# First attention: score tiles that continue the sum of the tile two back, and projections in a bank of their own

**Profile.** How to read it: one execution, slowest core, us unless ns; L and a number is a source line. 1 busy time by engine, 2 the same in 40 slices (tenths; PEclk the granted TensorE clock), 3 DMA queues, 4 the chain that set the end, 5 groups by cost and what they waited for, 6 DMA issues and landing times. The chain is left out here.

```text
span 3431.4 us, 56550 instructions
## 1 busy us (share of the span) xinstructions
PE 3121.3 (91%) x23432; PEld 1183.2 (34%) x23432; DVE 2434.6 (71%) x2957; ACT 1754.1 (51%) x1849; POOL 2068.2 (60%) x968
## 2 busy tenths in 40 slices
PE   2599999999999999999999999999597799999947
PEld 1233433333333343333333334333354133233324
DVE  6567777677667777777766776774435888888758
ACT  3144444444444444444445444445443488888833
POOL 0087798788888779878788877899520111111021
PEclk7799999999999999999999999999698699999969
DMA  1000000000000000000000000000210100000000
GB/s 59 0 5 1 1 7 1 1 1 7 1 1 7 1 1 7 1 1 1 7 1 1 3 1 1 1 1 1 66 30 11 42 9 6 6 9 6 4 1 25
DMA packets 24547, 28.92 MB, mean 8 GB/s; under 512 B 6431, under 2 KB 21216, under 8 KB 24290
## 3 DMA queue, kind: packets, MB, share of 16 engines
q1 hardware_dynamic: 24290, 25.30, 2.6%
HBM read 17.42 MB, written 2.10 MB: 6 GB/s over the span
## 5 line engine op out<-in xcount | busy, mean ns | idle before, releaser
L393 POOL TENSOR_TENSOR a_acc_p<-a_acc_p,a_prob 128x1024 f32<-128x1024 f32 x704 | 1716.4, 2438 | 356.8 <-ACT a_prob L451 285.0
L451 ACT ACTIVATE a_prob<-slot,a_mask_bias 128x1024 f32<-128x1024 f32 x928 | 989.1, 1110 | 926.4 <-PE slot L668 924.1
L485 DVE TENSOR_REDUCE a_part_max<-wide 128x2 f32<-128x1024 f32 x896 | 1091.5, 1218 | 493.3 <-PE wide L649 485.6
L683 PE MATMUL bank<-a_prob,a_val 128*64 128x512 f32 x3712 | 895.5, 604 | 0.2 <-ACT a_prob L451 0.2
L961 ACT ACTIVATE a_prob<-slot,a_mask_bias 128x1024 f32<-128x1024 f32 x416 | 455.1, 1115 | 65.5 <-PE slot L1119 51.9
L649 PE MATMUL wide<-a_k_hi,a_q_hi 64*128 64x512 f16 (+1 forms) x2048 | 359.6, 363 | 62.8 <-DVE a_part_max L485 57.9
L683 PEld LDWEIGHTS bank<-a_prob,a_val 128*64 128x64 f32 x3712 | 226.4, 136 | 435.0 <-issue 320.7
L668 PE MATMUL slot<-a_q_hi,a_k_hi 64*128 64x512 f16 x1856 | 353.3, 377 | 9.0 <-DVE a_k_lo L476 4.8
L1003 DVE TENSOR_REDUCE a_part_max<-wide 128x1 f32<-128x512 f32 x514 | 333.4, 683 | 36.9 <-PE wide L1107 20.1
L668 PE MATMUL slot<-a_q_lo,a_k_hi 64*128 64x512 f16 x1856 | 352.8, 377 | 0.0
L668 PE MATMUL slot<-a_shift,a_ones 64*128 64x512 f16 x1856 | 352.6, 377 | 0.0
(11 more groups left out here) (326 smaller groups left out, 3259.3 us busy)
## 6 DMA issues: line engine op xcount, KB each, us to landing
a_w_staged<-in_w SPq DMA_DIRECT2D x8, 384.0 KB, 3.2
x_res<-in_x SPq DMA_DIRECT2D x1, 2048.0 KB, 8.8
a_q_op<-a_hi SPq DMA_DIRECT2D x128, 16.0 KB, 1.8
out_x<-x_res SPq DMA_DIRECT2D x16, 128.0 KB
a_k_op<-mid_k_hi SPq DMA_DIRECT2D x32, 52.0 KB, 2.2
mid_context<-in_ctxt SPq DMA_DIRECT2D x1, 1601.0 KB, 6.6
mid_w_staged<-in_w1a SPq DMA_DIRECT2D x4, 385.0 KB, 3.6
ctx_rows<-in_ctx SPq DMA_DIRECT2D x1, 1536.0 KB
```

The source lines that it names most:

```text
L393: nc.gpsimd.tensor_tensor(acc, before, prob[:, k % R, :], ALU.add).then_inc(added_p, 1)
L451: nc.scalar.activation(prob[:, k % R, :], slot[:, :], ACT.Exp, bias=mbias[:, t:t + 1]).then_inc(probs_ready, 1)
L485: nc.vector.reduce_max(part_max[:, w % 2, :, j, c], pairs, AX.X).then_inc(max_used, 1)
L683: ins = nc.tensor.matmul(av[r, :], val[g % 2][:, t, r], prob[:, k % R, h * QB:(h + 1) * QB], start=(t == 0), stop=(t == NT - 1), tile_posi ...
```

**Old kernel.**

- time, median of 3 runs: 3434.55 us (3433.53 to 3437.57)
- profiled execution: own time, span: 3433.15 us, 3431.4 us
- TensorE busy, whole span: 3121.3 us (91%)
- TensorE, VectorE, ScalarE, GpSimd busy, 1000 to 1500 us: 492.7, 362.0, 240.1, 418.7 us
- granted TensorE clock, 1000 to 1500 us: 1.00
- TensorE waiting for a maximum reduction (L485), 300 to 2200 us (27 units): 14.2 us, 35 times
- TensorE waiting for a projection's low part (L476), 300 to 2200 us: 7.0 us, 31 times

**Reference program.**

```python
x = x + tanh(g_xattn[0]) * attention(ctx, layer_norm(x), mask, ...)

q = ln_lat @ Wq
k, v = split(concatenate([xn, ln_lat], axis=1) @ Wkv, 2, axis=-1)
weight = einsum('bhld,bhnd->bhln', q * scale, k * scale)
weight = where(full_mask, weight, neg)
out = einsum('bhln,bhnd->bhld', softmax(weight, axis=-1), v) @ Wout
```

**Patch.** Neighbouring keys are replaced by differences. Tiles 0 and 1 of a unit are computed as before, the shift product included. Every later tile starts from what its slot holds, the scores of the tile two back, and adds (key minus the key 256 rows earlier) by query; there is no shift product in it. The difference is made in full precision from a copy of the projected keys and split into a high and a low part; the maxima still use the plain high keys. Projections go one chunk at a time to the `side` bank, which the denominators, outputs and transposed maxima also use, at other tiles than before; the first group's go to halves of the slots. The staged weights are scaled in place, and their split is issued at tile 0 of a group's first unit, not at tile 4.

```diff
-        self.turns = [(0, 11), (0, 21), (1, 11), (1, 21), (2, 5), (2, 11), (2, 21), (3, 5), (3, 11), (3, 21)]
+        turns = [(0, 7), (0, 23), (0, 27), (1, 1), (1, 5), (1, 7), (1, 23), (1, 27), (2, 1), (2, 3), (2, 5), (2, 7),
+                 (2, 23), (2, 27), (3, 1), (3, 3), (3, 5), (3, 7), (3, 23), (3, 27)]
+        self.apart = 2
...
+        kd = [sb(f"k_step_hi{n}", [P, a.keys], FP16) for n in range(2)]
+        y, dy = sb("k_full", [P, 2, AHEAD + 512]), sb("k_step", [P, 2, 512])
...
+        def job_bank(g, i):
+            return m.slot[i // 2 % 2][:, i % 2 * QB:(i % 2 + 1) * QB] if g == 0 else side
...
-                    if u == 0 and t == 4 and g + 1 < a.groups:
+                    if u == 0 and t == 0 and g + 1 < a.groups:
                         split(g + 1)
...
+                n = key_chunk(i)
+                if n is not None:
+                    if n:
+                        act.wait_ge(lo_done, kq(g, i - 1))
+                    if n + 1 < a.nk:
+                        nc.scalar.activation(y[:, (n + 1) % 2, 0:AHEAD], src[:, w - AHEAD:w], ACT.Copy, scale=1.0 / WSCALE)
+                    nc.scalar.activation(y[:, n % 2, AHEAD:AHEAD + w], src[:, 0:w], ACT.Copy, scale=1.0 / WSCALE).then_inc(y_done, 1)
+                nc.scalar.activation(hi, src[:, 0:w], ACT.Copy, scale=(a.q_scale if n is None else 1.0) / WSCALE).then_inc(hi_done, 1)
+
+            def step_high(g, i):
...
+                nc.scalar.activation(kd[g % 2][:, at + s0:at + w], dy[:, n % 2, s0:w], ACT.Copy).then_inc(step_hi, 1)
...
+                nc.vector.scalar_tensor_tensor(dy[:, n % 2, s0:w], src[:, s0:w], 1.0 / WSCALE, y[:, n % 2, s0:w],
+                                               ALU.mult, ALU.subtract).then_inc(lo_done, 1)
+
+            def step_low(g, i):
...
+                nc.vector.tensor_tensor(kl[g % 2][:, at + s0:at + w], dy[:, n % 2, s0:w], kd[g % 2][:, at + s0:at + w],
+                                        ALU.subtract).then_inc(step_lo, 1)
...
                     if n < S:
                         pair(n)
+                    if k - 1 in a.job_at and a.job_at[k - 1][1] < a.nkq:
+                        project(*a.job_at[k - 1])
...
-                terms = [(kh[p], qh[p]), (kh[p], ql[p]), (kl[p], qh[p]), (None, None)]
+                whole = t < a.apart
+                k_hi = kh if whole else kd
+                terms = [(k_hi[p], qh[p]), (k_hi[p], ql[p]), (kl[p], qh[p])] + ([(None, None)] if whole else [])
...
+                        ins = nc.tensor.matmul(score_bank(w, t, h), left, right, start=(whole and n == 0), stop=(n == len(terms) - 1),
+                                               tile_position=(h * HALF, 0), skip_group_check=True)
```

More of the change, by code:

```diff
@@ L254, in __init__ @@
         self.nk, self.nkq, self.nv = len(self.kchunks), len(self.kchunks) + NU, len(self.vgroups)
-        self.kq_turns, self.v_turns = self.nkq // 2, self.nv // 2
-        self.turns = [(0, 11), (0, 21), (1, 11), (1, 21), (2, 5), (2, 11), (2, 21), (3, 5), (3, 11), (3, 21)]
+        self.jobs = self.nkq + self.nv
+        turns = [(0, 7), (0, 23), (0, 27), (1, 1), (1, 5), (1, 7), (1, 23), (1, 27), (2, 1), (2, 3), (2, 5), (2, 7),
+                 (2, 23), (2, 27), (3, 1), (3, 3), (3, 5), (3, 7), (3, 23), (3, 27)]
+        self.job_at = {((g - 1) * NU + u) * self.nt + t: (g, i) for g in range(1, self.groups) for i, (u, t) in enumerate(turns)}
+        self.apart = 2
         self.sums_at, self.invert_at, self.pieces, self.divide_at, self.out_at = 9, 12, 4, 16, (17, 19)
@@ L265, in stage_latent @@
     NT, NL, R, S = a.nt, a.nl, a.ring, a.steps
-    assert a.nkq == 12 and a.nv == 8 and len(a.turns) == a.kq_turns + a.v_turns
+    assert a.nkq == 12 and a.nv == 8 and len(a.job_at) == (a.groups - 1) * a.jobs and NT % 2
+    AHEAD = a.apart * P
     with Semaphores(nc, "a0") as sem, ExitStack() as ctx:
@@ L273, in stage_latent @@
         w_hi, w_lo = sb("w_hi", [P, 3 * DC * P], FP16), sb("w_lo", [P, 3 * DC * P], FP16)
-        w16, wscale = sb("w_scaled", [P, 3 * DC * P]), sb("w_scale", [P, 1])
+        wscale = sb("w_scale", [P, 1])
         wo = [sb(f"wo{n}", [P, D]) for n in range(2)]
@@ L299, in stage_latent @@
         proj_done, hi_done, lo_done = sem("proj_done"), sem("hi_done"), sem("lo_done")
+        y_done, step_hi, step_lo = sem("k_full_done"), sem("k_step_hi"), sem("k_step_lo")
         masks_ready, zeroed_rows, replaced, v_done = sem("masks_ready"), sem("zeroed_rows"), sem("replaced"), sem("v_done")
@@ L309, in stage_latent, with keys @@
         adds_v, adds_p = len(a.dve_tiles) - 1, len(a.pool_tiles) - 1
-        def proj_turn(u, t):
-            return a.turns.index((u, t)) if (u, t) in a.turns else None
         def kq(g, c):
-            return 12 * g + c + 1
+            return a.nkq * g + c + 1
+        def keys(g, n):
+            return a.nk * g + n + 1
         def vals(g, v):
-            return 8 * g + v + 1
-        order = [("proj", 0, i) for i in range(a.kq_turns + a.v_turns)]
+            return a.nv * g + v + 1
@@ L321, in stage_latent @@
+        side_uses = [("turn", 0)]
         for w in range(a.units):
             for t in range(NT):
[L323 to L336, removed]
@@ L338, in half @@
-        def half(what, z):
-            return m.slot[slot_of[what]][:, z * QB:(z + 1) * QB]
+                if w and t == a.sums_at:
+                    side_uses.append(("sums", w - 1))
+                if w and t in a.out_at:
+                    side_uses.append(("out", w - 1, a.out_at.index(t)))
+                if t == a.turn_at and w + 1 < a.units:
+                    side_uses.append(("turn", w + 1))
+                if w * NT + t in a.job_at:
+                    side_uses.append(("proj", *a.job_at[w * NT + t]))
@@ new lines, in stage_latent, with job_read, side_read @@
+        side_uses += [("sums", a.units - 1), ("out", a.units - 1, 0), ("out", a.units - 1, 1)]
+        side_before = dict(zip(side_uses[1:], side_uses))
+        def job_read(g, i):
+            if i < a.nkq:
+                return [(hi_done, kq(g, i)), (lo_done, kq(g, i))]
+            return [(v_done, vals(g, i - a.nkq))]
+        def side_read(what):
+            if what[0] == "turn":
+                return [(shift_ready, what[1] + 1)]
+            if what[0] == "sums":
+                return [(att_ready, what[1] + 1)]
+            if what[0] == "out":
+                return [(res_added, 2 * what[1] + what[2] + 1)]
+            return job_read(*what[1:])
@@ L341, in key_chunk, with score_bank @@
+        def score_bank(w, t, h):
+            return m.slot[(w * NT + t) % 2][:, h * QB:(h + 1) * QB]
+        def job_bank(g, i):
+            return m.slot[i // 2 % 2][:, i % 2 * QB:(i % 2 + 1) * QB] if g == 0 else side
         def key_chunk(c):
@@ L373, in split @@
                 if g:
-                    pool.wait_ge(proj_done, 20 * g)
+                    pool.wait_ge(proj_done, a.jobs * g)
                 nc.gpsimd.tensor_tensor(w_hi[:, :], w_st[:, :], scale, ALU.mult)
-                nc.gpsimd.tensor_tensor(w16[:, :], w_st[:, :], scale, ALU.mult).then_inc(w_scaled, 1)
+                nc.gpsimd.tensor_tensor(w_st[:, :], w_st[:, :], scale, ALU.mult).then_inc(w_scaled, 1)
                 pool.wait_ge(w_scaled, g + 1)
-                nc.gpsimd.tensor_tensor(w_lo[:, :], w16[:, :], w_hi[:, :], ALU.subtract).then_inc(w_split, 1)
+                nc.gpsimd.tensor_tensor(w_lo[:, :], w_st[:, :], w_hi[:, :], ALU.subtract).then_inc(w_split, 1)
             def add(w, t):
@@ L420, in project @@
             def project(g, i):
[L421 to L432, removed]
+                act.wait_ge(proj_done, a.jobs * g + i + 1)
+                src = job_bank(g, i)
+                if i >= a.nkq:
+                    tiles = a.vgroups[i - a.nkq]
+                    dst = val[g % 2][:, tiles[0]:tiles[-1] + 1, :].rearrange("p t c -> p (t c)")
+                    nc.scalar.activation(dst, src[:, 0:len(tiles) * P], ACT.Copy, scale=1.0 / WSCALE).then_inc(v_done, 1)
+                    return
+                hi, _, w = chunk(g, i)
+                n = key_chunk(i)
[7 more added lines that the diff above has]
+            def step_high(g, i):
+                n = key_chunk(i)
+                if n is None:
+                    return
+                at, w = a.kchunks[n]
+                s0 = AHEAD if n == 0 else 0
+                act.wait_ge(lo_done, kq(g, i))
+                nc.scalar.activation(kd[g % 2][:, at + s0:at + w], dy[:, n % 2, s0:w], ACT.Copy).then_inc(step_hi, 1)
             def take_raw(w):
@@ L449, in weigh @@
                         act.wait_ge(added_v, adds_v * v + max(a.dve_tiles.index(s), 1))
-                slot = m.slot[slot_of["scores", w, t]]
-                nc.scalar.activation(prob[:, k % R, :], slot[:, :], ACT.Exp, bias=mbias[:, t:t + 1]).then_inc(probs_ready, 1)
-            for i in range(a.kq_turns + a.v_turns):
```

(124 more changed lines are left out.)

**Predicted.** TensorE sets the pace in the first attention. Of 185 us removed, maxima-loop waiting leaves about 3.5 us per unit, addition waits about 0.6, 19 us in all; bank gain and extra costs about cancel: 3416 us, range 3378 to 3452.

**Outcome.** The kernel now needs 1.3% less time.

| | time, median | ratio to before (95% interval) |
|---|---|---|
| before | 3435.58 us | |
| with the change | 3394.35 us (3383.44 to 3395.76, 4 runs) | 0.9873 (0.9861 to 0.9885) |

The change makes the kernel 41 us faster. The forecast was 3416 us; the time lies inside its range of 3378 to 3452 us, but the gain is twice the 19 us forecast.

The account below looks back on a forecast made before the run.

Parts of the forecast that it names:

- the new waits behind VectorE's additions: First attention, behind VectorE's four additions per unit: TensorE waits some 3.4 us per unit against 0.5 before.
- the waits for projections that go away: First attention: score tiles no longer wait for a projection to leave their bank, 7 us.
- Of each 0.43 us removed, 0.18 turns into waiting, and 3.5 us per unit stay.: Even to odd maximum product: TensorE work falls to 1.52 us, the shared-buffer loop takes 1.70; about 3.5 us per unit remain.
- the reciprocals: Part of the forecast 3.4 us per unit of waiting: 0.5 us among the reciprocals.
- The start and the moved split give about 7 us back.: Extra copies at the start and the weight split inside GpSimd's longest additions run cost about the 7 us bank-wait gain.
- The rival to the slower side: Longer key-chunk work delays reductions half a microsecond, 56 times; moved split stalls probability ring: about 3455 us; slower 0.25.

**Why the gain was twice the forecast.**

The measured outcome, 41 us faster, is the shift product leaving 27 of 29 score tiles, minus what TensorE hands back in waiting for VectorE. Putting the shift product back, with everything else of the change kept, took 3454.98 us against 3394.35: leaving the product out is worth 60.6 us, and the moved projections, with the extra copies and the moved weight split, cost 18.6 us of it. TensorE issues about 5.8 us less per unit of 29 tiles, 185 us in all; the rest of that was lost at the maxima, whose products and reductions share one buffer. A distance here is the time from the start of one tile's maximum product to the start of the next one's. With each reduction made half as long the kernel took 3273.31 us, and the plain distance from an even maximum product to the next odd one (where no VectorE addition stands ahead of the reduction) fell from 1.72 to 1.52 us, the time of the matmuls in it.

Two steps of the forecast failed, both in size: the new waits behind VectorE's additions (2.9 us per unit forecast, 1.8 measured), and the waits for projections that go away (7 us in all forecast, about 27 measured).

Point by point:

- *Of each 0.43 us removed, 0.18 turns into waiting, and 3.5 us per unit stay.* The mechanism and the size were right at the plain tiles: a distance of 1.72 us, where 1.70 was forecast for the loop from product to reduction to product. But two of the distances, at tiles 26 and 28, stood at 1.99 and 1.72 us before and after and gained nothing, while the one at tile 24, with its shorter reduction, kept all of its 0.43 us. Kept in all: 11 times 0.24 plus 0.43, 3.07 us.
- *Waits behind VectorE's four additions grow from 0.5 to 3.4 us per unit.* This step failed in its size. They grew from 0.23 to 2.05 us, by 1.8 instead of 2.9. At tile 11 the forecast was 1.4 us and the mean wait 1.02; at 9, 17 and 19 it was 0.5 each, and 0.33, 0.51 and 0.20 came. The forecast had used 2.36 us for every addition, the mean of the kernel before. In the changed kernel, in three units of four, the one at tile 11 took 2.0 us and the one at tile 19 1.8, while the one at tile 17 took 2.7: an addition's length goes by when the GpSimd instruction then running ends (last section). No wait arose among the reciprocals, where 0.5 was forecast: a reduction and a reciprocal last 1.23 and 0.95 us, but their rows overlap on VectorE, and a pair of them follows the pair before after 1.95 us, two pairs in 3.90 us, and the two distances next to them take 3.91 us anyway. With three of the four additions cut to a quarter the kernel took 3342.59 us, 52 us less, so these waits were real, only smaller than forecast. With the shift product put back they were 1.28 us, so over half of their growth came with the moved projections.
- *Score tiles no longer wait for projections: 7 us.* This term was mis-sized, and is the clearest error of reading. The 7 us came from the list of waits. In the kernel before, query and key projections come two at a time, six times in a group of four units; the distance behind them was 2.61 us instead of 1.95 five times and 2.48 the sixth, which makes 0.96 us per unit and 27 us in all. Its end was set by a low part standing ahead of a reduction in VectorE's queue; the wait for the slot, 0.4 us by the starts, was hidden inside it. With the projections at their new place and the shift product put back, the distance behind a projection was 1.95 us.
- *The start and the moved split give about 7 us back.* The first scores start 7.2 us later. That the extra copies did this is not shown, as TensorE's granted clock differed too: 0.63 of full speed on average between 75 and 165 us, 0.71 in the kernel before. It rose to 1.00 at 180.9 us, before the change at 167.7, and the first unit took 69.9 us where the first units of later groups take 67.8. That the split adds a wait was not seen by itself. Not forecast at all: the distances that hold projections, now issued one at a time, grew by 0.36 us per unit, and the last group of four units, which has no projections, gains next to nothing (182.6 us, before 182.9). Its additions at tile 11 took up to 3.0 us, TensorE stood idle up to 1.9 us behind them, and twice its granted clock was at 0.50 for about 3 us afterwards. With the additions cut short that group took 176.0 us, at a clock of 1.00.

Per unit: 3.07 kept, plus 0.96, minus 1.82 and 0.36, is 1.85 us; 1.80 was measured. The forecast had 3.5, plus 0.25, minus 2.9. The direction followed from the right mechanism; the size of these two terms did not. That the time still came within the stated range is in part luck: 0.4 us too much kept and 0.36 us not forecast stand against 0.7 and 1.1 us the other way.

The rival to the slower side, longer work on each key chunk that delays reductions, showed plainly only in the first unit of a group, where the distance at tile 12 was 3.28 us against 2.56 in the others: there the low part of the first key chunk stands ahead of the reduction at tile 11, which starts about half a microsecond late.

The Trainium skill, on its page "Trainium Kernel Development and Optimization", section "Performance Expectations", calls matmul busy time a bad measure of how close a kernel is to the roofline, because matmuls are pipelined. The traces agree: TensorE was busy 475 of 500 us in the changed kernel, and still 121 us came out of the program by shortening another engine's instruction.

**What to carry to other kernels.**

When work is taken out of an in-order queue, look at each loop through a single buffer that the work lay in: here the buffer's loop of about 1.7 us, from product to reduction to the next product, became the limit as soon as TensorE had less than that to do in it. Read waits of a pipelined engine from the distance between the starts of the same instruction, since idle time was printed for only 0.23 of 0.66 us at one place and not at all for 0.20 us at another. Do not carry the mean length of an instruction over to another schedule when another engine can hold it up. Place short, late-needed work of an engine behind, not ahead of, the instruction that others wait for; here that order, the place and the bank of the projections changed together, so its own share is not shown.

**What the runs showed of the hardware.**

A VectorE addition of two SBUF operands on a quarter of the columns took 1.58 us on average where the whole took 2.28, and 0.43 us at its shortest. The reduction from PSUM, halved, went from 1.21 to 0.69 us. So much of such an addition's duration is not its own work. GpSimd was running additions of mostly 2.35 us for 87% of the time from 1000 to 1500 us. From the changed kernel:

```profile
1327.39 2.35 POOL L413 TENSOR_TENSOR a_acc_p<-a_acc_p,a_prob 128x1024 f32<-128x1024 f32 x1
1327.88 2.93 DVE L575 TENSOR_TENSOR a_acc_v<-a_acc_v,a_prob 128x1024 f32<-128x1024 f32 x1
...
1329.88 3.15 POOL L413 TENSOR_TENSOR a_acc_p<-a_acc_p,a_prob 128x1024 f32<-128x1024 f32 x1
```

VectorE's addition ends at 1330.81, 1.07 us after GpSimd's first one, and the GpSimd addition that starts meanwhile takes 3.15 us. By the unrounded times, 127 of the 128 whole VectorE additions of this kernel end 1.08 to 1.16 us after the end of a GpSimd instruction, whether they last 1.2 or 3.2 us; all 96 quarter additions of the run with short ones end 0.28 us after one. So a VectorE addition of this kind waited until the running GpSimd instruction had ended, and GpSimd's next one was held up in turn. The Trainium skill, "SBUF — State Buffer", section "SBUF: two separate sides", says that a VectorE instruction with two SBUF inputs and a GpSimd instruction that reads SBUF share a pair of ports, and that whichever starts first keeps it for its whole instruction. The traces agree with that by these end times; no run here took GpSimd away.
